# A graph layer on one core: the first layer norm moved to Pool and one wide VectorE product, the residual to an accumulating transfer

## The edit

ScalarE no longer normalises rows, and VectorE no longer makes the negative mean. Pool subtracts the mean from the four rows of x (`centre_x`), after the one-hot of the next group is ready, and VectorE multiplies all four rows by the reciprocal deviation in one instruction. The kept copy of x is gone: Pool adds beta to the scaled result and issues a transfer that reads x again and accumulates it on the result; the store of a group follows two turns later. The last three groups add x from the loaded tile instead. SyncE issues the loads of x, the first two ahead of the weights. The loop body holds eight turns.

```diff
-UNROLL = 4
-ACT_ROWS = 2
+UNROLL = 8
-KEEP = 8
+DIRECT = 2
...
-        def add_kept(eng, t):
+        def is_direct(t):
+            return t.general or (isinstance(t.g, int) and LAST - DIRECT <= t.g <= LAST)
+
+        def add_beta(eng, t):
             eng.wait_ge(s_scaled, t.g + 1)
-            eng.wait_ge(s_keep, t.g + 1)
             r = result[:, t.ring(OUT_BUFS), :, :]
-            eng.tensor_tensor(r, r, kept(t), ALU.add).then_inc(s_out, 1)
+            eng.tensor_tensor(r, r, beta_all[:, :].unsqueeze(1).to_broadcast([P, ROWS, P]), ALU.add).then_inc(s_beta, 1)
+
+        def add_loaded_x(eng, t, signal):
+            eng.wait_ge(s_beta, t.g + 1)
+            r = result[:, t.ring(OUT_BUFS), :, :]
+            eng.tensor_tensor(r, r, x_in[:, t.ring(X_BUFS), :].rearrange("p (r f) -> p r f", r=ROWS), ALU.add) \
+                .then_inc(signal, 1)
...
 # SyncE
+            def load_x(t):
+                if not there(t) or is_preloaded(t):
+                    return
+                wait_count(sp, s_cent, t.g - t.depth(X_BUFS) + 1)
+                row = LAST_BASE // ROWS if is_last(t) else t.g * P
+                sp.dma_start(x_in[:, t.ring(X_BUFS), :], x_rows[bass.ds(row, P), :]) \
+                    .then_inc(s_x[t.ring(X_BUFS)], 16)
...
                 def turn(at):
                     load_edges(at(LOAD_E_AHEAD))
+                    load_x(at(LOAD_X_AHEAD))
...
 # Pool
-            def keep_x(t):
-                pool.wait_ge(s_x[t.ring(X_BUFS)], (t.round(X_BUFS) + 1) * 16)
-                wait_count(pool, s_out, t.g - t.depth(KEEP) + 1)
-                pool.tensor_tensor(kept(t), x_in[:, t.ring(X_BUFS), :].rearrange("p (r f) -> p r f", r=ROWS),
-                                   beta_all[:, :].unsqueeze(1).to_broadcast([P, ROWS, P]), ALU.add) \
-                    .then_inc(s_keep, 1)
+            def centre_x(t):
+                pool.wait_ge(s_var, t.g + 1)
+                wait_count(pool, s_hat, t.g - t.depth(PAIR) + 1)
+                pool.tensor_tensor(x_cent[:, t.ring(PAIR), :, :],
+                                   x_in[:, t.ring(X_BUFS), :].rearrange("p (r f) -> p r f", r=ROWS),
+                                   mean_var[:, t.ring(PAIR), :, 0:1].to_broadcast([P, ROWS, P]), ALU.subtract) \
+                    .then_inc(s_cent, 1)
+            def add_x(t):
+                add_beta(pool, t)
+                pool.wait_ge(s_beta, t.g + 1)
+                pool.dma_start(result[:, t.ring(OUT_BUFS), :, :].rearrange("p r f -> p (r f)"),
+                               x_rows[bass.ds(t.g * P, P), :], accum_op=ALU.add).then_inc(s_xadd[t.ring(OUT_BUFS)], 16)
+            def store(t):
+                pool.wait_ge(s_xadd[t.ring(OUT_BUFS)], (t.round(OUT_BUFS) + 1) * 16)
+                store_result(pool, t, s_stored[t.ring(OUT_BUFS)])
...
                 def turn(at):
-                    wait_for_slot(at(LOAD_X_AHEAD))
-                    keep_x(at(3))
-                    load_x(at(LOAD_X_AHEAD))
-                    if not is_last(at(-2)):
-                        add_and_store(at(-2))
+                    wait_for_one_hot(at(1))
+                    centre_x(at(2))
+                    if is_direct(at(-2)):
+                        if not is_last(at(-2)):
+                            add_and_store_directly(at(-2))
+                    else:
+                        add_x(at(-2))
+                    if not is_direct(at(-4)):
+                        store(at(-4))
...
 # ScalarE
                     std_x(at(3))
-                    normalise_rows(at(2))
                     relu_h2(at(0))
...
 # VectorE
             def x_stats(t):
+                wait_count(dve, s_cent, t.g - t.depth(PAIR) + 1)
...
             def normalise(t):
                 dve.wait_ge(s_rstd1, t.g + 1)
+                dve.wait_ge(s_cent, t.g + 1)
                 wait_count(dve, s_xps, t.g - t.depth(PAIR) + 1)
-                for r in range(ACT_ROWS, ROWS):
-                    last = dve.tensor_scalar(x_hat[:, t.ring(PAIR), r, :], x_rows_of(t)[:, r, :],
-                                             mean_var[:, t.ring(PAIR), r, 0:1], rstd1[:, t.ring(PAIR), r:r + 1],
-                                             ALU.subtract, ALU.mult)
-                last.then_inc(s_hat, 1)
+                dve.tensor_tensor(x_hat[:, t.ring(PAIR), :, :], x_cent[:, t.ring(PAIR), :, :],
+                                  rstd1[:, t.ring(PAIR), :].unsqueeze(2).to_broadcast([P, ROWS, P]), ALU.mult) \
+                    .then_inc(s_hat, 1)
...
                     if is_last(at(-2)):
-                        dve.wait_ge(s_out, LAST)
-                        add_kept(dve, at(-2))
+                        dve.wait_ge(s_beta, LAST)
+                        add_beta(dve, at(-2))
+                        add_loaded_x(dve, at(-2), s_last_out)
```

More of the change, by code:

```diff
@@ L172, in gnn_layer @@
         x_in = sb("x_in", [P, X_BUFS, GROUP])
-        x_keep = sb("x_keep", [P, KEEP, GROUP])
         edges = sb("edges", [P, EDGE_BUFS, WINS, P])
@@ L180, in gnn_layer @@
         one_hot = sb("one_hot", [P, PAIR, WINS, WIN_COLS])
-        neg_mean = sb("neg_mean", [P, PAIR, ACT_ROWS])
+        x_cent = sb("x_cent", [P, PAIR, ROWS, P])
         x_hi = sb("x_hi", [P, PAIR, GROUP], F32R)
@@ L234, in gnn_layer @@
         s_hat = sem("x_hat_ready")
-        s_keep = sem("x_keep_ready")
+        s_beta = sem("beta_added")
+        s_xadd = [sem(f"x_added{i}") for i in range(OUT_BUFS)]
+        s_last_out = sem("last_out_ready")
         s_hot = sem("one_hot_ready")
@@ L238, in gnn_layer @@
         s_aggps = sem("agg_ps_ready")
-        s_hat_act = sem("x_hat_rows_ready")
-        s_nmean = sem("neg_mean_ready")
+        s_cent = sem("x_centred")
         s_xhi = sem("x_hi_ready")
@@ L342, in _, with load_first_x @@
                 sp.dma_start(next_i[0:DST_PARTS - 1, :], dst_runs[1:DST_PARTS, 0:1]).then_inc(s_next, 16)
+            def load_first_x(g):
+                sp.dma_start(x_in[:, g, :], x_rows[g * P:(g + 1) * P, :]).then_inc(s_x[g], 16)
+            load_first_x(0)
+            load_first_x(1)
             for tile, src in ((w1[:, 0, :], w1_dram[0:P, :]), (w1[:, 1, :], w1_dram[P:2 * P, :]),
@@ L351, in _ @@
                 sp.dma_start(tile[:, :], bass.AP(src.tensor, 0, [[0, P], [1, P]])).then_inc(s_weights, 16)
+            for g in range(2, X_BUFS):
+                load_first_x(g)
             def is_hoisted(t):
@@ L377, in turn @@
                     load_edges(at(LOAD_E_AHEAD))
+                    load_x(at(LOAD_X_AHEAD))
                     if is_last(at(-2)):
-                        sp.wait_ge(s_out, LAST + 1)
+                        sp.wait_ge(s_last_out, 1)
                         store_result(sp, at(-2), s_last_stored)
@@ L389, in turn @@
                 def turn(t):
+                    wait_count(sp, s_out, t.g)
+                    load_x(t)
                     with sp.Fori(0, GEN_BATCHES // GEN_EDGE_BUFS) as k:
@@ L416, in _ @@
                       channel_multiplier=0, allow_small_or_imprecise_dtypes=True).then_inc(s_iota, 1)
-            for g in range(X_BUFS):
-                pool.dma_start(x_in[:, g, :], x_rows[g * P:(g + 1) * P, :]).then_inc(s_x[g], 16)
             pool.memset(ident[:, :], 0.0).then_inc(s_ident0, 1)
@@ L440, in _ @@
             pool.wait_ge(s_weights, 16 * WEIGHT_LOADS)
[L442 to L456, removed]
@@ L473, in add_and_store, with add_and_store_directly @@
+            def add_and_store_directly(t):
                 if not there(t):
                     return
-                add_kept(pool, t)
-                store(t)
+                add_beta(pool, t)
+                add_loaded_x(pool, t, s_out)
+                pool.wait_ge(s_out, t.g + 1 if t.general else t.g - (LAST - DIRECT) + 1)
+                store_result(pool, t, s_stored[t.ring(OUT_BUFS)])
+            def add_x(t):
+                if not there(t):
+                    return
+                add_beta(pool, t)
+                pool.wait_ge(s_beta, t.g + 1)
+                pool.dma_start(result[:, t.ring(OUT_BUFS), :, :].rearrange("p r f -> p (r f)"),
+                               x_rows[bass.ds(t.g * P, P), :], accum_op=ALU.add).then_inc(s_xadd[t.ring(OUT_BUFS)], 16)
@@ L478, in fast, with wait_for_one_hot @@
+            def store(t):
+                if not there(t):
+                    return
+                pool.wait_ge(s_xadd[t.ring(OUT_BUFS)], (t.round(OUT_BUFS) + 1) * 16)
+                store_result(pool, t, s_stored[t.ring(OUT_BUFS)])
+            def wait_for_one_hot(t):
+                if there(t):
+                    pool.wait_ge(s_hot, t.g + 1)
             def fast():
                 def turn(at):
-                    wait_for_slot(at(LOAD_X_AHEAD))
-                    keep_x(at(3))
@@ L490, in turn @@
                 def turn(t):
-                    load_x(t)
-                    keep_x(t)
-                    add_and_store(t)
+                    centre_x(t)
+                    add_and_store_directly(t)
```

(19 more changed lines are left out.)

## What the kernel has to compute

```python
agg = segment_sum(edge_attr_128, dst, num_segments=50000)
h = relu(layernorm(x))                       # no scale, no shift
h = concatenate([h, agg], -1)
h = relu(h @ W1 + b1)
h = relu(h @ W2 + b2)
h = h @ W3 + b3
out = x + layer_norm(h) * ln_gamma + ln_beta
```

## The kernel as it stood

| what | value |
|---|---|
| median time | 550.84 us |
| profiled execution: time, span | 550.34 us, 548.7 us |
| PE busy | 515.1 us (94%) |
| VectorE (DVE) busy | 515.3 us (94%) |
| ScalarE (ACT) busy | 500.5 us (91%) |
| Pool busy | 361.7 us (66%) |
| HBM read, written | 65.19 MB, 25.60 MB |
| software transfer queue, hardware transfer queue | 28.5%, 25.4% of 16 engines' span |

### Profiler output for the unedited kernel

The page is one execution under the profiler, slowest core; times in us unless marked ns, Lnnn a source line. Parts: engine busy times, 40 slices in busy tenths (PEclk is TensorE's granted clock), DMA queues, the critical chain, the costliest instruction groups (busy, mean ns, idle before and its releaser), DMA issues.

```text
span 548.7 us, 16029 instructions
## 1 busy us (share of the span) xinstructions
PE 515.1 (94%) x3184; PEld 419.0 (76%) x3185; DVE 515.3 (94%) x2013; ACT 500.5 (91%) x1675; POOL 361.7 (66%) x408
## 2 busy tenths in 40 slices
PE   3699999999999999999999999999999999999980
PEld 2578878788788788788887777878888788788870
DVE  6889999999999999999999999999999999999952
ACT  2289999999999999999999999999999999999981
POOL 5657666667667667666676666766676677677631
PEclk9999999999999999999999999999999999999995
DMA  4356566565565555555655555555565565565311
GB/s 125 109 164 198 181 189 184 169 184 178 170 178 178 174 177 173 181 179 163 191 181 160 181 163 176 171 178 178 165 188 180 161 190 178 163 185 182 118 41 54
DMA packets 102105, 91.07 MB, mean 166 GB/s; under 512 B 13160, under 2 KB 89445, under 8 KB 102084
## 3 DMA queue, kind: packets, MB, share of 16 engines
q0 software_dynamic: 15760, 51.43, 28.5%
q1 hardware_dynamic: 86324, 39.41, 25.4%
HBM read 65.19 MB, written 25.60 MB: 165 GB/s over the span
## 4 chain that ended last, share of the span: by engine, by line
PE 87%; DVE 7%; issue 2%; ACT 1%; POOL 1%; DVEq 0%; ACTq 0%; POOLq 0%
PE agg_ps L998 22%; PE h_ps L1021 15%; PE y_ps L1031 14%; PE h_ps L1011 11%; PE h_ps L1012 8%; PE h_ps L1013 8%; PE x_ps L984 8%; DVE result L835 1%; DVE stats L758 1%; DVE x_hat L791 1%; DVE one_hot L816 1%; ACT squares L581 0%; DVE agg_lo L809 0%; PE agg_ps L911 0%; DVE mean_var L767 0%
## 5 line engine op out<-in xcount | busy, mean ns | idle before, releaser
L300 POOL TENSOR_TENSOR result<-result,x_keep 128x512 f32<-128x512 f32 x97 | 122.7, 1265 | 90.3 <-DVE result L835 90.3
L998 PE MATMUL agg_ps<-one_hot,edges 128*128 128x88 f32 (+1 forms) x1176 | 144.7, 273 | 0.1
L998 PEld LDWEIGHTS agg_ps<-one_hot,edges 128*128 128x128 f32 x1176 | 140.3, 193 | 0.4 <-issue 0.4
L1031 PEld LDWEIGHTS y_ps<-w3c,h 128*128 128x128 f32 x784 | 102.8, 191 | 48.2 <-issue 45.9
L464 POOL TENSOR_TENSOR x_keep<-x_in,beta_all 128x512 f32 (+1 forms) x98 | 127.0, 1297 | 15.4 <-issue 8.6
L835 DVE SCALAR_TENSOR_TENSOR result<-y_ps,rstd,gamma_all 128x128 f32<-128x128 f32 x392 | 109.3, 338 | 0.2
L1031 PE MATMUL y_ps<-w3c,h 128*128 128x128 f32 x784 | 103.4, 275 | 1.4 <-ACT y_ps L573 1.4
L1021 PE MATMUL h_ps<-h,w2s 128*128 128x512 f32 x196 | 104.2, 613 | 0.1
L581 ACT ACTIVATE squares<-y_ps 128x128 f32<-128x128 f32 x392 | 102.3, 280 | 0.0
L305 POOL DMA_DIRECT2D out_dram<-result x97 | 54.6, 563 | 61.3 <-POOL result L300 61.3
L530 ACT ACTIVATE x_hat<-x_in,neg_mean,rstd 128x128 f32<-128x128 f32 x196 | 85.2, 484 | 0.0
(11 more groups left out here) (108 smaller groups left out, 757.1 us busy)
## 6 DMA issues: line engine op xcount, KB each, us to landing
edges<-in_edge_attr_dram SPq DMA_DIRECT2D x588, 64.0 KB, 1.9
x_in<-in_x_dram POOLq DMA_DIRECT2D x98, 256.0 KB, 2.9
out_dram<-result POOLq DMA_DIRECT2D x97, 256.0 KB, 2.5
dst_i<-in_dst_dram SPq DMA_DIRECT2D x1, 195.3 KB
out_dram<-result SPq DMA_DIRECT2D x1, 168.0 KB
w<-in_L_gnn_W_dram SPq DMA_DIRECT2D x2, 64.0 KB, 2.4
dst_win<-in_dst_dram,row_i POOLq DMA_INDIRECT x5, 2.6
w2s<-in_L_gnn_W_dram SPq DMA_DIRECT2D x1, 64.0 KB, 2.6
```

The source lines that it names most:

```text
L300: eng.tensor_tensor(r, r, kept(t), ALU.add).then_inc(s_out, 1)
L998: last = pe.matmul(sums[:, :, q:q + n], edges[:, t.ring(EDGE_BUFS), w, :], hots[:, w, :, 0:n], start=True, stop=True)
L1031: last = pe.matmul(y[:, r * P:(r + 1) * P], h2[:, t.ring(PAIR), r * P:(r + 1) * P], w3c[:, :], start=False, stop=(r == ROWS - 1), skip_gro ...
```

## On the chip

New time over old: 1.0484, so slower.

The changed kernel takes 578.16 us (median of four runs, 577.44 to 579.39) against 551.21 us for the kernel before, beside it on the same chip: 1.0484 times as long, 95% interval 1.0468 to 1.05. The profiled execution has a span of 576.2 us.

What follows compares the result with a forecast made beforehand. TensorE was to bound the changed kernel: of at most 17 us from layer 1's wait, 11 us gained, about 1 us perhaps from the loop's back edge, 2 us lost at the end, giving 541 us, range 533 to 552 us.

Steps and rivals of the forecast that it cites:

- What binds at the start: Steady loop: TensorE, VectorE and ScalarE busy 97 to 99%; the chain of waits runs almost wholly through VectorE.
- the 0.55 us counted: VectorE's spare time per turn: 1.25 us of work taken off, one 512-wide product near 696 ns added.
- 0.97 us: ScalarE's spare time per turn, from losing its two rows.
- What the freed time is worth: TensorE's layer 1 weight-load wait, 0.18 us a turn: at most 17 us comes back, two thirds counted, 11 us.
- one more issue fits: SyncE's queue: waits 0.9 us a turn, so one more issue, 0.33 us like its edge loads, fits.
- The rival that the prediction named: Pool's adds and accumulating transfers delay VectorE's wide product, 1.27 us against 0.55 us slack: about 570 us; slower 0.15.

## Review

### Why the prediction was wrong

It forecast 541 us and a faster kernel; the kernel took 578.16 us, against 551.21 us before.

1. **What binds at the start: half right.** The prediction saw VectorE, TensorE and ScalarE all but full, and put VectorE at the head of the chain of waits. That holds in a short stretch of the loop; over the whole span the chain of the kernel before lies on TensorE for 87% and on VectorE for 7%. The change did free VectorE, though by less than was added up: in the kernel with the x loads issued by ScalarE its busy time in a turn is 4.95 us in place of 5.15 us, 0.2 us less and not the 0.55 us counted. Part of the difference is that the two normalising instructions overlap (59.6 us busy in 77 turns, 0.77 us for both and not 2 x 426 ns), and that the new product takes 798 ns where 696 was set. ScalarE's is 4.57 us in place of 5.09 us, 0.5 us less and not 0.97 us.
2. **What the freed time is worth: right in kind, where SyncE is out of the way, and near in number partly by luck.** Only the wait of TensorE's weight load before layer 1 was to come back, two thirds of its 0.18 us a turn, for a gain of 11 us and a time of 541 us. With the x loads issued by ScalarE, and nothing else altered, the changed kernel takes 542.41 us, and TensorE is busy 109.95 of 110 us. That wait fell from 13.5 to 2.9 us in 400 us, so nearly all of it came back: the 97 turns from the first layer 1 product to the last take 489.6 us in place of 502.9, 13.3 us less. Against this stands a start that is 3.4 us later, which the sum did not have.
3. **The step that failed: "one more issue fits" on SyncE.** The change moves the loads of x to SyncE, and the prediction set 0.33 us for each, the bare issue, against SyncE's 0.9 us of waiting in a turn. One term was too small and one was put at nothing. The issue with its address arithmetic takes 0.55 us from the end of the last edge issue to its own end (306.01 to 306.56 us in the trace). And the load of six window starts into SyncE's registers, whose growth the sum did not contain, went from a mean of 1.00 to 1.57 us under the accumulating transfers. Together that is 0.55 + 0.57 = 1.12 us against 0.9 us, an overrun of 0.22 us where the turn grew by 0.25 us, and against still less in the 5.03 us turn that TensorE alone would need.
4. **The main cause.** SyncE's stream became the slowest: 5.47 us a turn without a wait, against 5.22 us before with 0.9 us of waiting, and 56% of the chain of waits lies on it. From the first layer 1 product to the last, 97 turns took 21.6 us more than before; the other 5.9 us of the 27.5 us by which the profiled span grew are a start 4.1 us later, where VectorE's first normalising waits 3.98 us for Pool's subtraction, and an end 1.8 us longer. Since x is issued with little lead on that stream, a late turn of SyncE makes x late (24.3 us of waiting on VectorE in 400 us, 47 times in 73 turns) and the whole pipeline with it. Taking any one piece away, or giving x more lead, cures it: the x loads off SyncE, 542.41 us; the register load off SyncE, 542.92 us; the accumulating transfers out, 544.16 us; x issued nine turns ahead into eight buffers, 544.35 us.
5. **The rival that the prediction named: not what happened.** It was that Pool's adds and the second reading of x hold up VectorE's wide product, for about 570 us. The time came near that, but the product takes 798 ns, 0.1 us more than the one-hot product of nearly the same size, and with Pool's adds, the accumulating transfers and the product all in place 542.41 us was reached. The transfers did the harm through the register load: without them its mean is 1.17 us in place of 1.57 us, and without the register load they cost nothing that shows (542.92 us).
6. **What stays open.** The register load's length depends on more than the amount of traffic: with the accumulating transfer issued a turn later, one execution held stretches with a mean load of 1.36 us and a turn of 5.31 us, and others with 1.10 and 5.02 us. What exactly it waits behind was not isolated, nor whether the accumulating matters or just one more transfer. The longer loop body was not tried by itself; the cures at 542 to 545 us all contain it, so it is not what costs the 36 us between them and the changed kernel.

The Trainium skill (DMA: Bandwidth & Descriptors, section "Latency and other measured facts") gives the register load a floor of about 600 ns. The traces agree in so far as none is shorter: between 100 and 500 us the shortest take 713 to 716 ns for six values in each of the seven kernels that have this load, and the longest 2909 ns.

### What to carry to other kernels

An engine that only issues transfers has a turn like any other, and it has to be summed from all its instructions: register loads, address arithmetic and issues, not from its issues alone. When work is moved to such an engine, ask what the same change does to the length of what is already there, above all to loads that go through memory while more transfers run. A stream that is near its limit should feed its consumers with some turns to spare, since then a late turn is made up and not passed on: here nine turns of lead in place of five, with eight buffers in place of four, took the kernel from 578.16 to 544.35 us.

### What the runs showed of the hardware that was not expected

The load of six values from on-chip memory into SyncE's registers takes from 0.71 to 2.91 us. In the kernel before, and with the x loads on ScalarE and no accumulating transfers, its mean is 1.00 us, about half of the loads near 0.72 us and half near 1.27 us. With the accumulating transfers it is 1.57 us, whether SyncE or ScalarE issues x (1.56 us there), and with the same transfers but x issued nine turns ahead 1.20 us. An issue on SyncE is 0.33 us by itself and comes every 0.52 us in a row of six.
